# Local attention of a graph network: all five groups of turned counts loaded, and a split's third part written by the subtraction

## The edit

All five groups of each row are turned by transposing DMAs and stored, 125 pieces in place of 100, and all five are loaded in the local attention. TensorE's turns, their two PSUM tiles and ScalarE's copies go, and groups are multiplied in their plain order. Where a value is split into three bf16 parts, VectorE's second subtraction writes the third part itself; the fp32 remainder and the copy from it (by ScalarE, or by VectorE in the final network's first split) go. A semaphore `third` counts these parts.

```diff
-        turned_dram = nc.dram_tensor("turned", (NB, P, (NG - 1) * CHUNK), bf16, kind="Internal").ap()
+        turned_dram = nc.dram_tensor("turned", (NB, P, NG * CHUNK), bf16, kind="Internal").ap()
...
-            PIECES = [(b, u, group_order(b)[u]) for b in range(*ROWS) for u in range(NG - 1)]
+            PIECES = [(b, g) for b in range(*ROWS) for g in range(NG)]
...
                         def load(b):
-                            for u in range(BY_DMA):
+                            for u in range(NG):
...
-                        sp.wait_ge(S["w"], 3 * NG)
+                        sp.wait_ge(S["w"], 2 * NG)
+                        sp.wait_ge(S["third"], NG)
                         load(1)
...
-                            nc.scalar.activation(slot[:, b % 2, BY_DMA * GB:NB, :].rearrange("p c n -> p (c n)"), pT[b % 2][:, 0:CHUNK], ACT.Copy).then_inc(S["copied"], 1)
...
-                            for t in range(3):
+                            for t in range(2):
                                 for g in pair:
                                     act.wait_ge(S["left"], made[g, t])
                                     nc.scalar.activation(parts[:, group(g), t, :], rest[:, g % 2, :, :], ACT.Copy).then_inc(S["w"], 1)
...
-                            for t in range(2):
-                                for g in pair:
-                                    dve.wait_ge(S["w"], made[g, t])
-                                    v = rest[:, g % 2, :, :]
-                                    nc.vector.tensor_tensor(v, v, parts[:, group(g), t, :], ALU.subtract).then_inc(S["left"], 1)
+                            for g in pair:
+                                dve.wait_ge(S["w"], made[g, 0])
+                                v = rest[:, g % 2, :, :]
+                                nc.vector.tensor_tensor(v, v, parts[:, group(g), 0, :], ALU.subtract).then_inc(S["left"], 1)
+                            for g in pair:
+                                dve.wait_ge(S["w"], made[g, 1])
+                                nc.vector.tensor_tensor(parts[:, group(g), 2, :], rest[:, g % 2, :, :], parts[:, group(g), 1, :], ALU.subtract).then_inc(S["third"], 1)
...
-                        turn(0)
...
-                        turn(1)
...
-                            for u, g in enumerate(group_order(b)):
-                                if u < BY_DMA:
-                                    pe.wait_ge(by_dma[b % 2][u], 16 * (b // 2 + 1))
-                                else:
-                                    pe.wait_ge(S["copied"], b + 1)
+                            for g in range(NG):
+                                pe.wait_ge(by_dma[b % 2][g], 16 * (b // 2 + 1))
...
-                                if u == 0 and 1 <= b < NB - 1:
-                                    turn(b + 1)
...
-                                act.wait_ge(S["left"], 2 * n + 1)
+                                act.wait_ge(S["left"], n + 1)
                                 nc.scalar.activation(o[:, :, 1, :], rest, ACT.Copy).then_inc(S["part"], 1)
-                                act.wait_ge(S["left"], 2 * n + 2)
-                                nc.scalar.activation(o[:, :, 2, :], rest, ACT.Copy).then_inc(S["h_next"], 1)
...
-                            step(nc.vector.tensor_tensor(rest, rest, o[:, :, 1, :], ALU.subtract))
-                            nc.vector.tensor_copy(o[:, :, 2, :], rest).then_inc(S["h_split"], 1)
+                            nc.vector.tensor_tensor(o[:, :, 2, :], rest, o[:, :, 1, :], ALU.subtract).then_inc(S["h_split"], 1)
...
-                                nc.vector.tensor_tensor(rest, rest, o[:, :, 1, :], ALU.subtract).then_inc(S["left"], 1)
+                                nc.vector.tensor_tensor(o[:, :, 2, :], rest, o[:, :, 1, :], ALU.subtract).then_inc(S["h_next"], 1)
```

More of the change, by code:

```diff
@@ L88, in build @@
         x_dram, x_dram2, x_dram3 = (nc.dram_tensor(f"x_dram{k}", (NP, D), fp32, kind="Internal").ap() for k in range(3))
-        turned_dram = nc.dram_tensor("turned", (NB, P, (NG - 1) * CHUNK), bf16, kind="Internal").ap()
-        def group_order(b):
-            own = NG - 1 if b // GB < NG - 1 else 0
-            return [g for g in range(NG) if g != own] + [own]
+        turned_dram = nc.dram_tensor("turned", (NB, P, NG * CHUNK), bf16, kind="Internal").ap()
         counts = sb(ctx, "counts", [P, NB, NP], bf16)
@@ L1563, in gat @@
             ROWS = ((0, 9), (9, 17), (17, NB))[layer]
-            PIECES = [(b, u, group_order(b)[u]) for b in range(*ROWS) for u in range(NG - 1)]
-            LOOPS = [sum(g == b // GB for b, _, g in PIECES[:i]) for i in range(len(PIECES) + 1)]
+            PIECES = [(b, g) for b in range(*ROWS) for g in range(NG)]
+            LOOPS = [sum(g == b // GB for b, g in PIECES[:i]) for i in range(len(PIECES) + 1)]
             if general:
@@ L1598, in store @@
                         def store(i):
-                            b, u, g = PIECES[i]
+                            b, g = PIECES[i]
                             if g == b // GB:
@@ L1603, in store @@
                                 sp.wait_ge(piece_in[i % 2], 16 * (i // 2 + 1))
-                            sp.dma_start(turned_dram[b, :, u * CHUNK:(u + 1) * CHUNK], room[:, i % 2, :]).then_inc(piece_out[i % 2], 16)
-                        for i, (b, u, g) in enumerate(PIECES):
+                            sp.dma_start(turned_dram[b, :, g * CHUNK:(g + 1) * CHUNK], room[:, i % 2, :]).then_inc(piece_out[i % 2], 16)
+                        for i, (b, g) in enumerate(PIECES):
                             if i >= 2:
@@ L2006, in local_layer @@
             WD = D + 1
-            BY_DMA = NG - 1
             with ExitStack() as s:
@@ L2020, in local_layer @@
                 neg = A
-                pT = [pb(s, f"v_pT{t}", [P, 1024]) for t in range(2)]
                 pC = pb(s, "v_pC", [P, 1024])
                 pO = pb(s, "v_pO", [P, 1024])
-                names = ("const", "rng_r", "rng_t", "rng_s", "rng_b", "A", "left", "w", "turned", "copied", "used", "read", "done", "again",
+                names = ("const", "rng_r", "rng_t", "rng_s", "rng_b", "A", "left", "w", "third", "used", "read", "done", "again",
                          "x_new", "x_out", "var", "std", "loops")
                 S = {n: sem(f"v_{n}") for n in names}
-                by_dma = [[sem(f"v_dma{t}_{u}") for u in range(BY_DMA)] for t in range(2)]
+                by_dma = [[sem(f"v_dma{t}_{u}") for u in range(NG)] for t in range(2)]
                 x_in = [sem(f"v_x_in{t}") for t in range(2)]
@@ L2077, in _ @@
                     def _(act):
[L2078 to L2081, removed]
-                            nc.scalar.activation(slot[:, b % 2, BY_DMA * GB:NB, :].rearrange("p c n -> p (c n)"), pT[b % 2][:, 0:CHUNK], ACT.Copy).then_inc(S["copied"], 1)
-                        copy(0)
                         act.wait_ge(S["A"], 1)
@@ L2101, in _ @@
                         for b in range(NB):
-                            if b + 1 < NB:
-                                copy(b + 1)
                             if b:
@@ L2118, in weigh @@
                             if g >= 2:
-                                dve.wait_ge(S["w"], made[g - 2, 2])
+                                dve.wait_ge(S["third"], g - 1)
                             nc.vector.tensor_copy(rest[:, g % 2, :, D:WD], A[:, group(g)].unsqueeze(2))
@@ L2195, in _ @@
                                 pe.wait_ge(S["read"], b - 1)
-                            for u, g in enumerate(group_order(b)):
-                                if u < BY_DMA:
-                                    pe.wait_ge(by_dma[b % 2][u], 16 * (b // 2 + 1))
-                                else:
-                                    pe.wait_ge(S["copied"], b + 1)
+                            for g in range(NG):
+                                pe.wait_ge(by_dma[b % 2][g], 16 * (b // 2 + 1))
                                 if b == 0:
-                                    pe.wait_ge(S["w"], made[g, 2])
+                                    pe.wait_ge(S["third"], g + 1)
                                 for k in range(GB):
-                                    ins = nc.tensor.matmul(pO[:, b % 2 * 512:b % 2 * 512 + 3 * WD], slot[:, b % 2, u * GB + k, :],
+                                    ins = nc.tensor.matmul(pO[:, b % 2 * 512:b % 2 * 512 + 3 * WD], slot[:, b % 2, g * GB + k, :],
                                                            parts[:, g * GB + k, :, :].rearrange("p t w -> p (t w)"),
-                                                           start=(u == 0 and k == 0), stop=(u == NG - 1 and k == GB - 1), skip_group_check=True)
+                                                           start=(g == 0 and k == 0), stop=(g == NG - 1 and k == GB - 1), skip_group_check=True)
                                 ins.then_inc(S["used"], 1)
-                                if u == 0 and 1 <= b < NB - 1:
-                                    turn(b + 1)
         def local_attention(hN):
```

## What the kernel has to compute

```python
h = jnp.maximum(_layernorm(x, axis=-1), 0.0)
x = x + _L0_gnn_ref(h, edge_attr_128, edge_index, ...)   # attention with edge features
h = jnp.maximum(_layernorm(x, axis=-1), 0.0)
x = x + _L1_gnn_ref(h, edge_index, ...)                  # three graph attention layers
h = jnp.maximum(_layernorm(x, axis=-1), 0.0)
x = x + _L2_gnn_ref(h, edge_index, ...)                  # local attention
h = jnp.maximum(_layernorm(x, axis=-1), 0.0)
x = x + _L3_gnn_ref(h, edge_index, ...)                  # final network, three layers

# _L2_gnn_ref
x = jnp.tanh(features)
neighs = x[cols]
score = neighs @ high_atts[l] - ALPHA * (neighs @ diff_atts[l])
m = jax.ops.segment_max(score, rows, ...)
e = jnp.exp(score - m[rows])
att = e / jax.ops.segment_sum(e, rows, ...)[rows]
x = jnp.tanh(jax.ops.segment_sum(neighs * att[:, None], rows, ...))

# _L3_gnn_ref, one of three layers
agg = jax.ops.segment_sum(h[src], dst, num_segments=n)
z = (h + agg) @ W1[l] + b1[l]
z = relu((z - bn_mean[l]) * rsqrt(bn_var[l] + BN_EPS) * gamma[l] + beta[l])
h = relu(z @ W2[l] + b2[l])
```

## The kernel as it stood

| | before |
|---|---|
| median of three runs | 1694.39 us (1691.0 to 1695.71) |
| the profiled execution | 1698.97 us, its span 1697.3 us |
| busy: PE, DVE, ACT, POOL | 1508.9, 1085.3, 437.7, 466.6 us |
| local attention, first instructions to the last of its VectorE | 1210.5 to 1343.7 us of the span |
| last issue of a store of turned counts, in the three graph attention layers | 821.6, 979.2, 1157.4 us |
| first DMA issue of the stage after each | 866.3, 1037.7, 1210.5 us |
| last three transposes in the third of these layers, issued at | 1142.70, 1146.02, 1150.56 us |

### Its profile

One profiled execution on the slowest core, in us unless ns is written; L12 is line 12 of the kernel. 1 busy time (PEld: TensorE's weight loads), 2 busy tenths in 40 slices (PEclk: granted clock), 3 DMA queues, 4 the chain that ended last, 5 costly groups with the idle time before them and its releaser, 6 DMA issues. The chain is left out here.

```text
span 1697.3 us, 29898 instructions
## 1 busy us (share of the span) xinstructions
PE 1508.9 (89%) x10533; PEld 1196.3 (70%) x10533; DVE 1085.3 (64%) x2978; ACT 437.7 (26%) x1168; POOL 466.6 (27%) x494
## 2 busy tenths in 40 slices
PE   3599999999999964799979997999499799999997
PEld 2466666666666644699969996999356477777775
DVE  8488898888888864678757875889545631111111
ACT  4144444443434421500020002223423201111000
POOL 5377777777777731000000000000000000000000
PEclk9699999999999975799979997999699899999999
DMA  7644444444444413344123302442166300000100
GB/s 261 162 110 118 125 123 116 126 119 118 116 116 123 120 30 95 81 94 91 42 54 94 94 13 60 105 109 52 33 186 181 89 1 0 0 1 0 47 16 17
DMA packets 188060, 145.92 MB, mean 86 GB/s; under 512 B 86117, under 2 KB 180054, under 8 KB 187526
## 3 DMA queue, kind: packets, MB, share of 16 engines
q1 hardware_dynamic: 167034, 112.57, 24.4%
q0 software_dynamic: 13344, 27.57, 7.0%
q10 hardware_dynamic: 7532, 3.90, 0.9%
HBM read 92.35 MB, written 27.84 MB: 71 GB/s over the span
## 5 line engine op out<-in xcount | busy, mean ns | idle before, releaser
L400 POOL DMA_INDIRECT e_q<-q_table,src_i x417 | 422.1, 1012 | 166.7 <-issue 148.8
L1719 DVE SCALAR_TENSOR_TENSOR g_acc<-g_acc,g_al,counts 128x640 f32<-128x640 f32 x375 | 323.8, 886 | 90.3 <-PE g_ps L1818 79.4
L1818 PE MATMUL g_ps<-g_val,g_acc 128*128 128x129 f32 x2500 | 288.5, 278 | 4.5 <-DVE g_acc L1719 2.3
L1818 PEld LDWEIGHTS g_ps<-g_val,g_acc 128*128 128x128 f32 x2500 | 286.1, 195 | 5.7 <-ACT g_val L1667 4.3
L2481 PE MATMUL i_pZ<-counts,i_first 128*128 (+1 forms) x1500 | 205.1, 298 | 10.8 <-DVE i_first L2539 10.2
L845 PE MATMUL e_pC<-e_koh,e_loh 128*128 128x448 bf16 x834 | 180.1, 341 | 23.1 <-DVE e_koh L640 20.5
L2481 PEld LDWEIGHTS i_pZ<-counts,i_first 128*128 128x128 bf16 x1500 | 147.6, 99 | 66.1 <-issue 12.8
L640 DVE TENSOR_SCALAR e_koh<-e_iota,e_key 128x800 bf16<-128x800 f16 x417 | 172.1, 440 | 0.2 <-PE e_pC L845 0.2
L663 DVE CUSTOM_DVE_ANT_0 e_z<-e_z,e_a,e_lin 128x128 f32<-128x128 f32 x417 | 125.5, 349 | 70.1 <-ACT e_z L501 70.1
L845 PEld LDWEIGHTS e_pC<-e_koh,e_loh 128*128 128x128 bf16 x834 | 76.5, 99 | 122.8 <-DVE e_koh L640 43.4
L490 ACT ACTIVATE e_found<-e_pC 128x448 bf16<-128x448 f32 (+1 forms) x278 | 124.8, 502 | 104.3 <-PE e_pC L845 104.3
(11 more groups left out here) (334 smaller groups left out, 1527.7 us busy)
## 6 DMA issues: line engine op xcount, KB each, us to landing
e_eT<-in_edge_T SPq DMA_DIRECT2D x139, 192.0 KB
turned<-g_room SPq DMA_DIRECT2D x100, 160.0 KB, 2.0
v_slot<-turned SPq DMA_DIRECT2D x100, 160.0 KB, 2.4
counts<-counts SPq DMA_DIRECT2D x3, 2400.0 KB, 16.7
e_drow<-in_dst_jp SPq DMA_DIRECT2D x139, 48.0 KB
e_q<-q_table,src_i POOLq DMA_INDIRECT x417
e_kwin<-k_table SPq DMA_DIRECT2D x139, 16.1 KB
k_table<-counts SPq DMA_DIRECT2D x5, 322.5 KB, 8.9
```

What stands on the lines that cost most here:

```text
L400: nc.gpsimd.indirect_dma_start(out=q_rows[:, g % RING, k, :], out_offset=None, in_=table, in_offset=bass.IndirectOffsetOnAxis(ap=ids[:, g, ...
L1719: nc.vector.scalar_tensor_tensor(ring[:, n % SLOT, :], r[:, c % 2, :], C[:, b:b + 1], counts[:, b, c * CHUNK:(c + 1) * CHUNK], ALU.max, AL ...
L1818: ins = nc.tensor.matmul(pO[c % 2][:, at(k, WD):at(k, WD) + WD], ring[:, n % SLOT, k * P:(k + 1) * P], val[:, b, :], start=(b == 0 and k i ...
```

## Forecast, written ahead of the run

TensorE was taken to set the local attention's pace. Gains of 6.2 (turns), 0.8 (local attention split) and 1.8 us (final network) sum to 8.8 us, giving 1685.6 us, between 1680.5 and 1690.5.

## Measured

About level: a run takes 0.40% less time than it did.

The changed kernel took 1686.14 us (median of five runs, 1685.11 to 1687.57); the kernel before, run on the same chip among them, took 1692.86 us (median of five, the three of the table among them). The ratio is 0.9960, 95% interval 0.9946 to 0.9975: faster by about 6.7 us, and the interval runs from 4.2 to 9.1 us.

What follows compares the result with a forecast made beforehand.

Steps and rivals of the forecast that it cites:

- TensorE's time for turning: Local attention rows: one group of turns costs 0.27 us; 23 of 25 turns leave the path, about 6.2 us.
- ScalarE's copies: Local attention: the copies of turned groups hid beside TensorE, so no gain was counted for removing them.
- The loads keep up: Local attention: five loads a row, DMA engines about 84% busy from 63%, each load issued almost two rows ahead.
- the feared case: Local attention: loads set the row at 5.5 us, 24 rows lose 26 us, kernel about 1718 us; chance of slower 0.04.
- The 25 further transposes and stores: Three graph attention layers: 3.6 us each adds about 33, 29, 29 us to chains with 45, 58, 53 us spare; hidden.
- The shorter split in the local attention: Local attention: the third part written by the difference shortens only the last, single group's splitting, about 0.8 us.
- The term that was mis-sized: Final network: first group 0.85 us sooner and TensorE no longer held to VectorE's pace, together about 1.8 us.

## Review

### Why the prediction was right, and where one term was not

The kernel took 1686.14 us, where 1685.6 us had been forecast, and was faster by 6.7 us, where 8.8 us had been. That the time came out within 0.6 us is partly luck: it was counted from 1694.39 us, the median of three runs, and beside the changed kernel the kernel before took 1692.86 us, so that a gain forecast 2.1 us too large met a start 1.5 us too high.

**The main cause is TensorE's time for turning.** From its second row on the local attention is a run of products without a gap on TensorE, and before the change nearly every row also turned five blocks there, with the clock granted at full speed. Taking those turns away brought the rows from 4.43 to 4.16 us apart, and the second row to the 25th from 101.69 to 95.68 us: 6.0 us. With the five loads alone, and the splits as before, the same stretch took 95.67 us and the kernel was 5.2 us faster; with the turns put back as products that nobody reads, and nothing else undone, it took 101.69 us again. The forecast of 6.2 us came from comparing a row that turns with the last row, which does not, and counting 23 turns; 22 of them lie between the readings of the second and the 25th row. Over the whole stage the kernel with the turns put back and the changed one differ by 6.40 us.

The Trainium skill (TensorE: Matmul & The Clock Gate, section Back-to-back issue gap) gives for a single product at full clock its columns / 2.4 ns plus 2.5 ns, and other figures for a sustained stream of weight loads and products, about 81 ns at 128 columns and about 131 ns at 512. By the first form a row of 25 products of 387 columns would take 4.09 us, an estimate; by the second each product would take less than 131 ns and a row less than 3.3 us, an estimate too. The traces show 4.16 us a row, 166 ns a product, so here the first form holds within 2% and the second does not. The same form makes five products of 128 columns 0.28 us, an estimate, and the second 0.41 us; the traces show 0.27 us.

**ScalarE's copies were free before**, as forecast: with the turns put back and no copy, the rows were as far apart as with the copies.

**The loads keep up**, as forecast. That the fifth load of each row would make the loads, not TensorE, set the row was the feared case, 5.5 us a row. The DMA engines' share rose from 63% to 77% between 1250 and 1300 us of the span, where 84% had been worked out, and the landing from 2.4 to 2.7 us. In the rows at full clock TensorE waited for no load: 576 products ran in one piece. A load is issued when its place is read for the last time, two rows less one group ahead of its use, which leaves it 7.5 us (2 x 4.16 - 4.16 / 5).

**The 25 further transposes and stores stay hidden**, as forecast. They were to add 33, 29 and 29 us to the three layers' chains of transposes, and the chains came 36, 29 and 34 us closer to the next stage. The last stores of the three graph attention layers were issued by 852.7, 1002.9 and 1185.7 us, and the next stages began at 861.4, 1032.3 and 1204.9 us. The three layers took 170.9, 171.0 and 172.6 us, before 171.4, 171.4 and 172.8 us. The first has 8.7 us left of the 45 us that it had.

**The shorter split in the local attention** (VectorE's second subtraction writes the third part, and the copy goes) was forecast at 0.8 us, from its last, single group. Alone it gave 0.97 us. Together with the loads the stage gained 6.87 us, 0.36 us less than the two apart (6.26 and 0.97 us). In the profiled executions these 0.36 us lie between the last five products of the first row and the reading of the second row's sums: 8.54 us in the changed kernel (1231.20 - 1222.66), 8.18 us with the five loads alone (1229.52 - 1221.34). The five products ran at half clock in the changed kernel and at full clock before. The windows view of before, then of the changed kernel, over those five products:

```profile
1229.20:1230.20 1.00, 0.98 (x5) 0.42 (x5) 0.00 (x0) 0.47 (x1) 0.00 (x0) 1.00 0.13 15
```

```profile
1222.70:1224.40 1.70, 1.70 (x5) 0.52 (x5) 0.00 (x0) 0.00 (x0) 0.00 (x0) 0.50 0.41 116
```

That alone cost little, because TensorE then waits for the second row's first load: from the first of the five products to the first of the second row it takes 2.15 us in the changed kernel and 2.09 us with the loads alone, where the five ran at full clock. The other 0.30 us lie in the second row, which starts at half clock in both kernels and stays there longer in the changed one. The timeline, then the windows view from the second row's first product to the reading of its sums, of the changed kernel and of the one with the loads alone:

```profile
1224.81 1.47 PE L2178 MATMUL v_pO<-v_parts,v_slot 128*128 128x387 bf16 x4 [0.38 <-DMA v_slot<-turned]
...
1224.81:1231.20 6.39, 6.39 (x27) 3.30 (x28) 1.93 (x10) 0.31 (x1) 0.00 (x0) 0.68 0.95 299
```

```profile
1221.34 0.99 PE L2175 MATMUL v_pO<-v_parts,v_slot 128*128 128x387 bf16 x5 [1.60 <-ACT v_parts L2077]
1223.43 3.09 PE L2175 MATMUL v_pO<-v_parts,v_slot 128*128 128x387 bf16 x9 [1.10 <-DMA v_slot<-turned]
...
1223.43:1229.52 6.09, 6.09 (x27) 3.20 (x28) 1.31 (x8) 0.31 (x1) 0.00 (x0) 0.72 0.95 289
```

Whether these 0.36 us belong to the change is not shown: there is one profiled execution of each kernel.

**The term that was mis-sized is the final network's**: 1.8 us had been forecast, 0.85 us for the first group's earlier arrival and about 0.95 us because TensorE would be "no longer held to VectorE's pace". The first part came, 0.86 us; the second did not come at all. From its first product to the transposition after the 150th, TensorE took 20.75 us before and 20.75 us after, and 20.83 and 21.03 us in the kernel with the short split alone and in the one with the turns put back, which has the short split too. It had hardly been held: it works through its first products at half clock while VectorE goes on making groups, so that with the long split only the fifth group was waited for. Before, TensorE's weight loads stood still there for 0.34 us:

```profile
1349.45 16.72 PEld L2481 LDWEIGHTS i_pZ<-counts,i_first 128*128 128x128 bf16 x120 [10.58 <-issue]
1366.51 3.49 PEld L2481 LDWEIGHTS i_pZ<-counts,i_first 128*128 128x128 bf16 x30 [0.34 <-DVE i_first L2539]
```

In the changed kernel that wait is gone, and the half clock lasts a little longer. The windows view from the first product on, at two microseconds a line (busy us of PE and PEld, granted clock, DMA share, GB/s), before and changed:

```profile
1349.50:1351.50 2.00, 2.00 (x9) 1.29 (x10) 0.50 0.26 90
1351.50:1353.50 2.00, 2.00 (x11) 1.23 (x9) 0.50 0.00 0
1353.50:1355.50 2.00, 2.00 (x15) 1.48 (x14) 0.78 0.00 0
1355.50:1357.50 2.00, 2.00 (x19) 1.64 (x17) 1.00 0.00 0
```

```profile
1336.15:1338.15 2.00, 2.00 (x9) 1.30 (x10) 0.50 0.81 244
1338.15:1340.15 2.00, 2.00 (x11) 1.22 (x9) 0.50 0.04 12
1340.15:1342.15 2.00, 2.00 (x13) 1.41 (x12) 0.66 0.00 0
1342.15:1344.15 2.00, 2.00 (x19) 1.64 (x17) 1.00 0.00 0
```

The third line, 0.66 where it was 0.78, holds 13 products in place of 15; 0.12 of a window of 2 us is 0.24 us of full clock, about what the wait had cost (at most 0.34 us). The third line of the kernels with the loads alone, with the short split alone and with the turns put back:

```profile
1339.32:1341.32 2.00, 2.00 (x17) 1.61 (x16) 0.96 0.00 0
```

```profile
1345.95:1347.95 2.00, 2.00 (x12) 1.40 (x11) 0.63 0.00 0
```

```profile
1342.28:1344.28 2.00, 2.00 (x10) 1.32 (x9) 0.52 0.00 0
```

With the loads alone, which keep the long split, the clock came back soonest, and TensorE waited 0.39 us for the fifth group and took 20.75 us all the same. The two kernels with the short split had 0.06 and 0.28 us less of full clock than the changed one, and took 0.08 and 0.28 us longer. That the clock took back the gain is read from these rows; no run tried it apart.

So the traces hold 6.87 + 0.86 = 7.7 us of the 8.8 us forecast, and the runs 6.7 us, in an interval (4.2 to 9.1 us) that holds both sums.

### What to carry to other kernels

Where TensorE runs without a gap, as here, a small product on it costs its full duration in every turn of the loop, and moving the work to an engine with room, here DMA at 77% after the move, gave just that back; the work that went with it on another engine, here ScalarE's copies, was worth nothing. Compare an iteration that has the suspected work with one that lacks it: here the last row, 4.16 us for 4.43, told the gain to 0.2 us in advance. A slow producer need not hold a consumer that starts at half clock: here TensorE waited less than 0.4 us of 20.75. Look for the consumer's idle time before counting a faster producer as a gain.

### What the runs showed of the hardware that was not expected

The stretch before the local attention scatters far more than the stages behind it: with code unchanged up to there its first issue came at 1210.52 us in one profiled execution and at 1204.80 us in another, while the rows of the local attention took 101.69 us in all three kernels that turn on TensorE. A difference of a few us is better read from stage lengths than from spans.

The granted clock was not settled by what TensorE did within the stage. In the kernel with the short split alone and in the changed kernel with the turns put back, TensorE had the same turns and products up to the end of the first row, at the same distances from the stage's first issue, and the last five products of that row began 17.73 us after it in both. They took 0.99 us at full clock in the first (1222.53 us of its span) and 1.77 us at half clock in the second:

```profile
1218.39 1.77 PE L2186 MATMUL v_pO<-v_parts,v_slot 128*128 128x387 bf16 x5 [1.51 <-DVE v_parts L2119]
```

What decided it no run here shows.

The final network's first 150 products took 20.75 us up to the transposition behind them in both kernels with the long split, though the clock came back sooner in one (0.96 against 0.78 in the third two microseconds), and 20.75 to 21.03 us in the three with the short one, where it came back later (0.66, 0.63 and 0.52).
